# Attention scores in four row groups on four PSUM banks, and inner activations turned between the halves of the down product

### What is the reference?

```python
x = layernorm(x + mixer(x))      # two 7-tap convolutions, gate, decay scan, projection, RMS norm
x = layernorm(x + attention(x, ctx))  # 16 heads of 8, causal mask, softmax, projection
x = layernorm(x + moe(x))

def moe(x):                      # top 2 of 8 experts, each linear routed by itself
    g = sum_e c_gate[e] * (x @ w_gate[e].T)      # 128 -> 512
    u = sum_e c_up[e]   * (x @ w_up[e].T)
    inner = silu(g) * u
    return sum_e c_down[e] * (inner @ w_down[e].T)   # routed by logits of inner
```

### What was edited?

For the tiles of QUAD (0 and 4 to 7) the steps S and ST of p = 0 only reserve their banks (S also writes its mask), and the products of all four row groups are issued with p = 1, on four banks: for tiles 4 to 7 those of TURN and LOGIT take the second half. IT of tiles 1 and up stands between the two halves of D of the tile before, in the bank of the up product, and its results alternate between two buffers, ITH/ITL and AUX. The down logits move to a bank of the down product. The write and read of AUX move from SyncE's queue to ScalarE's (step AS). The lists of steps are placed anew.

```diff
+QUAD = [0, 4, 5, 6, 7]
-TILE_AT = [-0.5, 3.5, 1.5, 5.0, 10.0, 10, 11.0, 13.0, 13.0, 13.5, 13.5, 16.5, 18.0, 24.5, 24.5]
+TILE_AT = [-0.5, 3.5, 3.0, 3.5, 8.5, 9, 12.0, 12.0, 12.0, 12.5, 13.5, 17.0, 18.0, 22.5, 28.0]
...
-            if half == 0 and t == B - 1:
+            if half == 0 and t < B:
                 yield ("IT", t)
-    if t < B - 1:
+    else:
         yield ("IT", t)
...
-            return (ITH[:, :], ITL[:, :]) if t + 1 < B else (XH[:, 0, 0:I], XL[:, 0, 0:I])
+            return (AUX[:, 0:I], AUX[:, I:2 * I]) if t % 2 else (ITH[:, :], ITL[:, :])
+
+        def inner_bank(t):
+
+            return product_bank(t, 1) if t else TURN
...
+            if job[0] in ("S", "ST") and job[1] in QUAD[1:] and job[2]:
+                return TURN
             return PAIRS[n % 2] if n < FIRST_JOBS else LATER
+
+        def score_banks(what, t, p):
+
+            b = LOGIT if p and t in QUAD[1:] else pair_bank(what, t, p)
+            return slice(b, b + 2)
...
+                elif what == "AS":
+
+                    act.wait_ge(c_aux, 3)
+                    act.dma_start(AD.rearrange("a (c j) -> (a c) j", j=P), FOLD.bitcast(F32)).then_inc(st_a, 16)
+                    act.wait_ge(st_a, 16)
+                    act.wait_ge(c_id, 6)
+                    act.dma_start(AUX[0:A_ROWS, :].bitcast(F32), AD[:, 0:A_COLS]).then_inc(ld_aux, 16)
...
+                    if t in QUAD and p == 0:
+                        continue
                     for g in range(NG):
-                        for s in range(2):
-                            r = 32 * (2 * p + s)
-                            last = mm(PS[:, b + s, g * P:(g + 1) * P], QS[r:r + 32, g, c],
+                        for s in range(0 if t in QUAD else 2 * p, 2 * p + 2):
+                            r = 32 * s
+                            last = mm(PS[:, score_bank(what, t, s), g * P:(g + 1) * P], QS[r:r + 32, g, c],
                                       KS[r:r + 32, g, c],
                                       start=False, stop=g == NG - 1, skip_group_check=True)
-                    last.then_inc(pe_s, 1)
+                            if g == NG - 1 and s % 2:
+                                last.then_inc(pe_s, 1)
...
-                        if r == 0:
+                        if r == 0 and t > 1:
+                            pe.wait_ge(f_itl, t)
+                        elif r == 0:
                             pe.wait_ge(f_int, t)
```

More of the change, by code:

```diff
@@ L61 @@
 MASK_HI, MASK_LO, MAX_HI, MAX_LO = range(COPIES - 1, 4 * COPIES, COPIES)
-EARLY = {'PE': [('WM', 4), ('WM', 1), ('WM', 1), ('GC', 0), ('GC', 1), ('O', 0), ('K', 0), ('KN', 0), ('V', 0), ('C1', 0), ('X1', 0), ('C1', 1), ('KN', 1), ('Q', 0), ('V', 1), ('C1', 2), ('S', 0, 0), ('O', 1), ('C1', 3), ('S', 0, 1), ('C1', 4), ('A', 0), ('ST', 0, 0), ('ST', 0, 1), ('X1', 1), ('C1', 5), ('C1', 6), ('C1', 7), ('PV', 0, 0), ('PV', 0, 1), ('QN', 0), ('C1', 8), ('WO', 0), ('S', 1, 0), ('X2', 0), ('C1', 9), ('S', 1, 1), ('LG', 0), ('C1', 10), ('C1', 11), ('C1', 12), ('C1', 13), ('T', 0), ('T', 1), ('A', 1)], 'ACT': [('AX',), ('GT', 0), ('O', 0), ('W', 0), ('WN', 0), ('KE', 0), ('W', 1), ('KN', 0), ('X1', 0), ('GT', 1), ('W', 2), ('WN', 1), ('QE', 0), ('KN', 1), ('WN', 2), ('W', 4), ('W', 3), ('O', 1), ('X1', 1), ('ST', 0, 0), ('ST', 0, 1), ('DC',), ('W', 5), ('QN', 0), ('W', 6), ('WN', 3), ('W', 7), ('WN', 6), ('WN', 4), ('X2', 0), ('LG', 0), ('T', 0), ('WN', 5), ('T', 1), ('WN', 7)], 'DVE': [('GC', 0), ('AX',), ('GC', 1, 0), ('QW',), ('GC', 1, 1), ('GT', 0), ('GC', 1, 2), ('GC', 1, 3), ('O', 0), ('N1', 0), ('N1A', 0), ('GC', 1, 4), ('KE', 0), ('N1B', 0), ('GC', 1, 5), ('GC', 1, 6), ('KN', 0), ('V', 0), ('GT', 1), ('QE', 0), ('KN', 1), ('V', 1), ('O', 1), ('S', 0, 0), ('S', 0, 1), ('N1', 1), ('NM', 0), ('N1A', 1), ('A', 0), ('N1B', 1), ('PV', 0, 1), ('RD',), ('WO', 0), ('N2', 0), ('S', 1, 0), ('LG', 0), ('QN', 0), ('T', 0), ('S', 1, 1), ('NM', 1), ('T', 1), ('A', 1)], 'POOL': [('GT', 0), ('N1', 0), ('WA', 0), ('N1B', 0), ('VM', 0), ('WA', 1), ('GT', 1), ('X1', 0), ('WA', 2), ('N1', 1), ('N1B', 1), ('X1', 1), ('ST', 0, 0), ('ST', 0, 1), ('N2', 0), ('WA', 3), ('WA', 4), ('WA', 6), ('VM', 1), ('XE', 0), ('WA', 5), ('XE', 1), ('XE', 2), ('WA', 7), ('XE', 3)], 'SP': [('AX',), ('W', 0), ('KN', 0), ('W', 1), ('KN', 1), ('MX',), ('W', 2), ('MS',), ('W', 3), ('W', 4), ('W', 5), ('W', 6), ('QN', 0)]}
@@ L66 @@
-LATE = {'ACT': [(4.5, ('W', 11)), (2.7, ('WN', 9)), (7.699999999999999, ('WN', 11)), (2.0, ('W', 10)), (0.5, ('W', 9)), (2.2, ('WN', 10)), (-3.0, ('W', 8)), (0.7000000000000002, ('WN', 8))], 'DVE': [], 'POOL': [(1.2999999999999998, ('WA', 10)), (10.8, ('WA', 11)), (2.3000000000000003, ('WA', 9)), (1.3000000000000007, ('WA', 8))], 'SP': [(-5, ('W', 7)), (13.5, ('W', 8))]}
+EARLY = {'PE': [('WM', 4), ('WM', 1), ('WM', 1), ('GC', 0), ('GC', 1), ('O', 0), ('K', 0), ('KN', 0), ('V', 0), ('C1', 0), ('X1', 0), ('C1', 1), ('KN', 1), ('Q', 0), ('V', 1), ('C1', 2), ('S', 0, 0), ('O', 1), ('C1', 3), ('S', 0, 1), ('C1', 4), ('A', 0), ('ST', 0, 0), ('X1', 1), ('ST', 0, 1), ('C1', 5), ('C1', 6), ('C1', 7), ('PV', 0, 0), ('PV', 0, 1), ('QN', 0), ('C1', 8), ('WO', 0), ('C1', 9), ('S', 1, 0), ('S', 1, 1), ('X2', 0), ('LG', 0), ('C1', 10), ('C1', 11), ('C1', 12), ('C1', 13), ('T', 0), ('T', 1), ('A', 1)], 'ACT': [('AX',), ('GT', 0), ('AS',), ('O', 0), ('W', 0), ('WN', 0), ('KE', 0), ('W', 1), ('KN', 0), ('W', 2), ('X1', 0), ('GT', 1), ('WN', 1), ('QE', 0), ('KN', 1), ('WN', 2), ('W', 4), ('W', 3), ('O', 1), ('W', 5), ('ST', 0, 0), ('X1', 1), ('ST', 0, 1), ('DC',), ('W', 6), ('WN', 3), ('W', 7), ('WN', 6), ('WN', 4), ('X2', 0), ('LG', 0), ('WN', 5), ('QN', 0), ('T', 0), ('T', 1), ('WN', 7)], 'DVE': [('GC', 0), ('AX',), ('GC', 1, 0), ('GT', 0), ('GC', 1, 1), ('GC', 1, 2), ('GC', 1, 3), ('O', 0), ('QW',), ('N1', 0), ('N1A', 0), ('GC', 1, 4), ('KE', 0), ('N1B', 0), ('GC', 1, 5), ('GC', 1, 6), ('KN', 0), ('V', 0), ('GT', 1), ('QE', 0), ('KN', 1), ('V', 1), ('O', 1), ('S', 0, 0), ('S', 0, 1), ('N1', 1), ('NM', 0), ('N1A', 1), ('A', 0), ('N1B', 1), ('PV', 0, 1), ('RD',), ('WO', 0), ('N2', 0), ('S', 1, 0), ('LG', 0), ('QN', 0), ('S', 1, 1), ('T', 0), ('NM', 1), ('T', 1), ('A', 1)], 'POOL': [('GT', 0), ('N1', 0), ('WA', 0), ('N1B', 0), ('VM', 0), ('WA', 1), ('GT', 1), ('WA', 2), ('N1', 1), ('X1', 0), ('N1B', 1), ('X1', 1), ('ST', 0, 0), ('ST', 0, 1), ('WA', 3), ('N2', 0), ('WA', 4), ('VM', 1), ('WA', 6), ('XE', 0), ('WA', 5), ('XE', 1), ('XE', 2), ('WA', 7), ('XE', 3)], 'SP': [('MX',), ('W', 0), ('KN', 0), ('W', 1), ('MS',), ('W', 2), ('W', 3), ('W', 4), ('KN', 1), ('W', 5), ('W', 6), ('QN', 0)]}
@@ L72 @@
+LATE = {'ACT': [(4.5, ('W', 11)), (2.7, ('WN', 9)), (7.699999999999999, ('WN', 11)), (1.7000000000000002, ('WN', 8)), (1.0, ('W', 9)), (-5, ('W', 8)), (0.5, ('W', 10)), (2.7, ('WN', 10))], 'DVE': [], 'POOL': [(1.2999999999999998, ('WA', 10)), (1.8000000000000007, ('WA', 8)), (0.30000000000000027, ('WA', 9)), (15.3, ('WA', 11))], 'SP': [(12.5, ('W', 8)), (-4, ('W', 7))]}
 TURNED = 2
-TILE_AT = [-0.5, 3.5, 1.5, 5.0, 10.0, 10, 11.0, 13.0, 13.0, 13.5, 13.5, 16.5, 18.0, 24.5, 24.5]
-SCALED_AT = [22.5, 30.5, 31.5, 32.5, 35.5, 35.0, 37.5, 44.0, 45.0]
@@ L75 @@
-PAIR_AT = [6.5, 7.0]
-SPAN = {1: (-1.5, 6.5), 2: (7.0, 23.5)}
-BRANCH_AT = [-13.5, 6.0, 8.0, 8.5, 15.4, 16.5, 18.5]
+QUAD = [0, 4, 5, 6, 7]
+TILE_AT = [-0.5, 3.5, 3.0, 3.5, 8.5, 9, 12.0, 12.0, 12.0, 12.5, 13.5, 17.0, 18.0, 22.5, 28.0]
+SCALED_AT = [21.5, 32.0, 32.0, 32.5, 33.5, 36.0, 37.5, 42.5, 45.0]
+PAIR_AT = [5.0, 7.5]
+SPAN = {1: (-1.5, 6.0), 2: (7.0, 24.5)}
+BRANCH_AT = [-15.5, 6.0, 8.0, 10.0, 16.0, 17.9, 20.5]
 def tile_plan(t):
@@ L108, in expert_plan @@
                 yield ("T", 6 + e // 2)
-            if t and e == 4:
+            if t and e == 5:
                 yield ("L", t - 1)
@@ L127, in expert_plan @@
                     yield ("F", t - 2)
-            if half == 0 and t == B - 1:
+            if half == 0 and t < B:
                 yield ("IT", t)
-    if t < B - 1:
+    else:
         yield ("IT", t)
-    elif t == B:
+    if t == B:
         yield ("F", t - 1)
@@ L297, in decoder_layer @@
         PS = ctx.enter_context(nc.psum_tensor("PS", [P, 8, 512], F32))
-        B_GC, B_CC, B_O = [0, 2, 3], 2, [1, 4, 4]
-        PAIRS, LATER = [5, 0], 5
+        B_GC, B_CC, B_O = [1, 3, 4], 3, [2, 0, 4]
+        PAIRS, LATER = [5, 1], 5
         FIRST_JOBS = 7
         ONE = 7
-        TURN, LOGIT = 0, 4
+        TURN, LOGIT = 1, 0
         FOLD_RAW, FOLD_ALL = PT[0:A_ROWS * A_FOLD, 0, 0, :], PT[0:A_ROWS * A_FOLD, 0, 1, :]
@@ L429, in product_bank @@
         def product_bank(t, which):
-            return 1 + (4 * t + which) % 3
+            return 2 + (4 * t + which) % 3
         def turn_bank(k):
@@ L441, in inner, with logit_bank @@
         def inner(t):
-            return (ITH[:, :], ITL[:, :]) if t + 1 < B else (XH[:, 0, 0:I], XL[:, 0, 0:I])
+            return (AUX[:, 0:I], AUX[:, I:2 * I]) if t % 2 else (ITH[:, :], ITL[:, :])
+        def inner_bank(t):
```

(90 more changed lines are left out.)

### What does the profiler show before the change?

One profiled execution on the slowest core, in us unless ns is written; L12 is line 12 of the kernel. 1 busy time (PEld: TensorE's weight loads), 2 busy tenths in 40 slices (PEclk: granted clock), 3 DMA queues, 4 the chain that ended last, 5 costly groups with the idle time before them and its releaser, 6 DMA issues.

```text
span 287.3 us, 4800 instructions
## 1 busy us (share of the span) xinstructions
PE 255.0 (89%) x1756; PEld 185.7 (65%) x1756; DVE 184.3 (64%) x549; ACT 91.2 (32%) x168; POOL 105.2 (37%) x132
## 2 busy tenths in 40 slices
PE   6839868883989889999999999999999999999991
PEld 3635534432767656767877777787777777787871
DVE  4645681457886768648755973877497368485365
ACT  3135637704845503331231143034113313122000
POOL 4140533344943832193137118413811551250011
PEclk9977999867599999999999999999999999999997
DMA  6943998997778040370050018004000400500000
GB/s 217 384 132 63 246 240 248 269 185 189 151 209 156 5 73 3 148 255 2 0 159 0 3 38 266 0 0 159 5 0 17 143 0 2 156 1 9 2 0 18
DMA packets 14901, 29.84 MB, mean 104 GB/s; under 512 B 1807, under 2 KB 8207, under 8 KB 14878
## 3 DMA queue, kind: packets, MB, share of 16 engines
q1 hardware_dynamic: 12142, 22.24, 23.4%
q0 software_dynamic: 1728, 6.29, 13.2%
q10 hardware_dynamic: 1008, 1.01, 1.1%
HBM read 26.14 MB, written 4.46 MB: 106 GB/s over the span
## 4 chain that ended last, share of the span: by engine, by line
PE 63%; DVE 16%; issue 8%; DMA 4%; POOL 4%; ACT 3%; POOLq 0%; DVEq 0%; ACTq 0%
PE PS L1127 24%; PE PS L1179 13%; PE PS L894 3%; PE PS L1023 3%; PE PS L1060 3%; DMA AD<-XH 3%; PE PS L1049 3%; PE PS L1018 2%; PE PS L1063 2%; PE PS L913 2%; DVE ROOM L1452 2%; DVE NM L1319 2%; PE PS L1154 2%; PE PS L1139 1%; DVE CAND L1230 1%
## 5 line engine op out<-in xcount | busy, mean ns | idle before, releaser
L1127 PE MATMUL PS<-WH,XH 128*128 128x512 f32 x128 | 57.2, 447 | 0.4 <-DVE XL L1401 0.4
L1127 PE MATMUL PS<-WH,XL 128*128 128x512 f32 x128 | 51.1, 399 | 0.0
L1127 PE MATMUL PS<-WL,XH 128*128 128x512 f32 x128 | 51.0, 399 | 0.0
L699 POOL TENSOR_TENSOR ROOM<-ROOM,X2T 128x512 f32<-128x512 f32 x24 | 31.0, 1325 | 7.3 <-DMA ROOM<-CGD 7.3
L675 POOL TENSOR_SCALAR_AFFINE_SELECT PT<-PT 128x1024 f32<-128x1024 f32 x16 | 18.5, 1160 | 33.4 <-ACT PT L809 33.4
L1127 PEld LDWEIGHTS PS<-WH,XH 128*128 128x128 f32 x128 | 24.4, 190 | 6.8 <-DVE XL L1401 0.8
L1127 PEld LDWEIGHTS PS<-WH,XL 128*128 128x128 f32 x128 | 24.3, 190 | 5.9
L1127 PEld LDWEIGHTS PS<-WL,XH 128*128 128x128 f32 x128 | 24.6, 192 | 3.2 <-issue 0.2
L894 PE MATMUL PS<-XT,DIAG 128*128 128x256 f32 (+1 forms) x56 | 23.6, 559 | 1.0 <-ACT DIAG L756 1.0
L1179 PE MATMUL PS<-WH,ITH 128*128 128x512 f32 x56 | 23.7, 423 | 0.0
L619 POOL TENSOR_SCALAR R<-M 128x1 f32<-128x1 f32 x8 | 1.5, 192 | 58.0 <-DVE M L1465 58.0
(11 more groups left out here) (182 smaller groups left out, 499.4 us busy)
## 6 DMA issues: line engine op xcount, KB each, us to landing
ROOM<-CGD SPq DMA_DIRECT2D x12, 512.0 KB, 4.5
ROOM<-w_gate SPq DMA_DIRECT2D x4, 512.0 KB, 8.4
WL<-w_gate POOLq DMA_DIRECT2D x4, 512.0 KB, 7.3
ROOM<-w_up SPq DMA_DIRECT2D x4, 512.0 KB, 5.9
ROOM<-w_down SPq DMA_DIRECT2D x4, 512.0 KB, 5.1
WL<-w_up POOLq DMA_DIRECT2D x4, 512.0 KB, 6.3
WL<-w_down POOLq DMA_DIRECT2D x4, 512.0 KB, 7.9
KD<-LOW SPq DMA_DIRECT2D x6, 256.0 KB, 2.6
```

The source lines that it names most:

```text
L699: g.tensor_tensor(cb, cb, X2T[:, None, :].broadcast_to([P, 4, P]), ALU.mult).then_inc(f_xe, 1)
L1127: last = mm(PS[:, product_bank(t, r), :], a[:, r, cut], w[:, r, e * I:(e + 1) * I], start=e == 0 and n == 0, stop=e == E - 1 and n == 2)
```

### What were the times without the change?

| | |
|---|---|
| Time, median of 3 (range) | 289.37 us (288.35 to 291.05) |
| Profiled execution, its time / its span | 289.06 us / 287.3 us |
| Granted TensorE clock, mean | 0.952 |
| TensorE busy, matrix products | 255.0 us (89%) |
| TensorE weight loads (overlapped) | 185.7 us (65%) |
| VectorE / ScalarE / GpSimd busy | 184.3 / 91.2 / 105.2 us |
| Chain that ended last: TensorE, VectorE, issue, DMA | 63%, 16%, 8%, 4% |

### What was expected?

The prediction took TensorE to bound the kernel from about 127 us on; 4 us from tiles 4 to 7, 2.5 from AUX and 0.5 from tile 0 summed to 7 us, giving 282.4 us, range 278.5 to 287.0.

### What happened to the run time?

Change in run time: +2.1%.

The changed kernel takes 293.93 us (median of 10 executions, 293.13 to 298.64), the kernel before 288.45 us (286.60 to 291.08) beside it: a ratio of 1.0211, 95% interval 1.0167 to 1.0255. It is slower by 5.5 us; 282.4 us were forecast.

A forecast was written before the change was run, and what follows sets the result against it.

The forecast's parts named there:

- a gain of 3 us in the front: Before the experts: 2.5 us from AUX landing sooner and 0.5 us from tile 0's own merged scores.
- the bias rows AUX land some 3.5 us sooner: Early front: AUX written from ScalarE's queue lands near 15 us instead of 18.9; 2.5 us of the gain kept.
- a half-speed clock that eats the early gain: Front, part of the strongest way to no gain or a loss, about 291 us; slower was given 0.05.
- tile 0's own merged scores give perhaps 0.5 us: Front, tile 0: its score products merged over four row groups save perhaps 0.5 us.
- with four row groups two bursts take about as long as one: Score products: a tile's four bursts take 2.4 us; merging and fewer tiling changes give at most 1.4 us a tile.
- the 1.4 called the most: Upper limit in us per tile from merged score bursts and one change of tiling fewer in S and ST.
- 1.0 us a tile, 4 us in all: Tiles 4 to 7: saving counted for four row groups, below 1.4 us as weight loads may stay partly serial.
- the next gate product stalls 0.5 us on the low part of the inner turn: After the second down half, six tiles: 0.5 us stall each, part of the loss case of about 291 us.

### Why was the prediction wrong?

The main cause of the slowdown is the new order of TensorE's work in the front, before tile 0 reaches the experts: tile 0's scores merged over four row groups, and two steps moved in TensorE's list. With tile 0's scores back in two row groups at a time and the two steps put back, and every other part of the change kept, the kernel took 287.55 us against 293.93: a ratio to the kernel before of 0.9966 in place of 1.0211. The first down product of tile 0 lay at 125.1 us before, and with the changed front at 131.5 us in one trace and 129.2 in another; with the restored front, and a step moved that first runs behind that product, it lay at 124.5. The sum had a gain of 3 us in the front and of 4 us behind it; the traces show a loss of 4.1 to 6.5 us in the front and a gain of 0.9 behind it.

- **Forecast: the bias rows AUX land some 3.5 us sooner, and 2.5 of it reach the end.** This failed twice. The write of AUX, taken as 3 us once it left the loaded queue, took 5.98 us on the other queue and began at 9.82; TensorE's first product with AUX came 1.0 us earlier. And the chain of tile 0 that was to hand this on was treated as unchanged. TensorE runs its list in order, and the lists of the diff were passed over as placement only. In them the merged scores of tile 0 wait for the slot of their second half (first score product 4.6 us behind the first mask, 0.5 before), so both row maxima follow each other on VectorE (38.3 to 40.7 us), and the transposed scores stand behind a turn that waits 1.7 us for Y. PV of tile 0 came 3.2 us later and LG, its router logits, 6.05 us later (0.75 and 3.6 in another execution with the same front). Even with the front restored little of the early gain came through: tile 0's scores began 2.2 us earlier than before the change, its first expert input was turned 0.5 us earlier. In between, four convolution products took 3.24 us at a granted clock of 0.58 where they had taken 1.89 at 1.00. The forecast had named this, a half-speed clock that eats the early gain, as a way to a loss; its sum held no term for it.
- **A delay that no run put back.** VectorE made tile 0's X, which TensorE turns (step X2) before LG, in 2.14 us where it took 0.35 before. GpSimd multiplied 128x512 numbers at the same time (57.10 us), which it had begun only later before the change. LG came 2.0 us later than before even with the front restored (58.83 us against 56.80). The forecast had no term for it, and its share of the time is not known.
- **Forecast: tile 0's own merged scores give perhaps 0.5 us.** The sign was wrong. With tile 0 alone taken apart again (and both parts of its transposed scores ahead of the turn that waits for Y) the kernel took 292.35 us, a ratio of 1.0111, and PV of tile 0 started 3.5 us earlier (1.0 against the other trace of the changed front). Merging two bursts helped where TensorE was the limit; on this chain of waits it made the first half wait for the second.
- **X2's place was not weighed at all.** With X2 of tile 0 alone put ahead of tile 1's second scores again the kernel took 291.53 us, a ratio of 1.0075. The logits were not earlier, since X itself was late (TensorE waited 3.10 us for it). But the eight convolution products behind them, which must end before the expert inputs may be written, took 3.69 us instead of 6.49 in the trace, at a granted clock of 1.00 instead of 0.56. That this is how the time was won is an inference: with X2 ahead they also took 6.05 us in the kernel before and 5.53 in one execution of the kernel with the restored front.
- **Forecast: with four row groups two bursts take about as long as one.** This was right: sixteen products took 0.60 us, as eight did, and with the smaller terms each tile gave TensorE 1.46 us, a little over the 1.4 called the most. The Trainium skill (TensorE: Matmul & The Clock Gate, "Why this matters for your kernels") says that products in distinct row groups run at the same time; the trace agrees, with 0.60 us for either number.
- **Forecast: 1.0 us a tile, 4 us in all, since TensorE bounds the kernel there.** The step that failed is that a TensorE busy 25.40 of 25.40 us leaves nothing else close to the limit. The distance of two tiles fell by 0.44 us and the whole stretch from tile 0's first down product to tile 6's by 0.9. Of the 1.46 us a tile, 1.02 came back: 0.74 at two waits for VectorE, the rest in small steps whose cause is open. VectorE still does two row maxima of 1.2 us each, now close behind each other and behind the low part of the moved inner turn, and then waits 1.0 us, as before, for the root that GpSimd takes for the final norm of an earlier tile, before it makes the last low part of the up inputs. With that final norm moved to a stretch in which VectorE was idle, the wait ahead of the fifth up product went (0.86 to 0.35 us for step A and what follows it), and the stretch was 1.1 to 1.8 us shorter than in two traces with the same front. So VectorE's chain was the limit at that product; 0.23 us a tile then came back at GpSimd, and in the time (a ratio of 0.9954 for 0.9966) no gain is clear of noise. The Trainium skill (TensorEngine Tiling (Array Packing), "PSUM Bottleneck") says that tiling speeds up TensorE but not the emptying of PSUM; the trace agrees, with 1.22 and 1.19 us for the maxima after the change and 1.21 and 1.19 before.

VectorE's timeline of the changed kernel shows that chain; between 188.0 and 201 us the engine has next to no gap but the wait for GpSimd:

```profile
189.44 0.68 DVE L1455 TENSOR_TENSOR AUX<-PS,AUX 128x512 fp32r<-128x512 f32 x1
...
190.64 1.22 DVE L1351 TENSOR_REDUCE NM<-PS 128x8 f32<-128x1024 f32 x1
...
192.51 1.19 DVE L1351 TENSOR_REDUCE NM<-PS 128x8 f32<-128x1024 f32 x1
...
200.03 0.35 DVE L1502 TENSOR_SCALAR ROOM<-ROOM,M,R 128x128 f32<-128x128 f32 x1 [1.00 <-POOL R L633]
200.29 1.29 DVE L1433 TENSOR_TENSOR XL<-ROOM,XH 128x512 fp32r<-128x512 f32 x2
```

- **Forecast, as a risk: the next gate product stalls 0.5 us on the low part of the inner turn.** It did not: no gate product waits for the inner activations in TensorE's list.

Left open: which of the three places (the later scores, the turn ahead of the transposed scores, the maxima one behind the other on VectorE) made up how much of what tile 0 apart gave back, since they were put back together. A further run of the kernel with the restored front gave 290.65 to 296.25 us at a granted clock of 0.68 and 0.66 in two stretches where the changed kernel had 1.00; why it ran so is not known, and no execution of this kernel near 287.55 us was traced. The restored front was seen a third time, with the norm moved as well, at a ratio of 0.9954 to the kernel before.

### What carries over to other kernels?

Read a moved list of steps as part of the change: on an engine that works in order, a step put ahead of another hands on its waits, and in a stretch bound by latency this reaches the end (here 4.1 to 6.5 us at the first down product), while work taken out of a busy engine counts only until the next engine's chain is the longer one (here 0.44 of 1.46 us a tile). Before counting such a saving, follow the second engine through the same stretch and ask how long it could go on without a gap. Pack products together where TensorE is the limit, and leave them apart where the first half feeds a chain. And before a difference between two traces is put down to an edit, look for a second trace of the same code: here two with the same front lay 2.4 us apart.

### What did the runs show of the hardware?

- Sixteen products of 32x128 by 128 columns in four row groups took the 0.60 us that eight took in two: no sign here that the weight loads hold each other up.
- The same eight convolution products of 512 columns took 3.69 us at a granted clock of 1.00 and 6.49 us at 0.56. The first was in three traces out of four with X2 of tile 0 put ahead (5.53 us at 0.66 in the fourth), the second, within 0.1 us, in three out of three without; the kernel before, with X2 ahead and a wait of 1.28 us in place of 3.1, had 6.05 at 0.61.
- A scale of 128x128 on VectorE took 2.14 us in the changed kernel while GpSimd multiplied 128x512 (VM, from 57.10 us), and 0.35 us before, where that had not begun. In the kernel before, an operation on 128x2 numbers took 1.47 us (at 57.92) beside the same GpSimd product (from 57.44), and 0.16 us for the next tile. No run moved either, so that the two are tied is an inference.
